# A layer with quantised weights: token-major, one pipeline of 8 units over five engines

## Time and profile before

| | |
|---|---|
| median of 3 runs | 2252.6 us (2238.38 to 2256.27) |
| profiled execution: its own time / span | 2238.47 us / 2236.3 us |
| granted TensorE clock, whole program | 0.914 |
| busy over the span: PE, DVE, ACT, POOL | 87%, 63%, 52%, 37% |
| stretch 567 to 600 us: busy PE, DVE, ACT, POOL | 12.68, 14.15, 16.15, 0 us; clock 0.60 |
| stretch 600 to 696 us: busy PE, DVE, ACT, POOL | 33.07, 56.72, 49.10, 0 us; clock 0.52 |

### The profile page before, as it was taken

One profiled execution on the slowest core, in us unless ns is written; L12 is line 12 of the kernel. 1 busy time (PEld: TensorE's weight loads), 2 busy tenths in 40 slices (PEclk: granted clock), 3 DMA queues, 4 the chain that ended last, 5 costly groups with the idle time before them and its releaser, 6 DMA issues. The chain is left out here.

```text
span 2236.3 us, 51051 instructions
## 1 busy us (share of the span) xinstructions
PE 1937.9 (87%) x20208; PEld 1377.7 (62%) x20208; DVE 1415.2 (63%) x2462; ACT 1161.3 (52%) x2407; POOL 825.1 (37%) x1071
## 2 busy tenths in 40 slices
PE   4888999967435899999999978799999989999786
PEld 2335787843123588888888863688778856633332
DVE  3645887864463567777777433688777766944434
ACT  3445555553454766666666435455555552056452
POOL 0002454510000566665666410476666640034200
PEclk8998999987555999999999989899999988989998
DMA  6000100100000310000000012344434420000100
GB/s 272 1 1 1 58 29 29 38 1 0 1 0 1 125 48 13 22 22 13 22 13 22 22 74 108 100 131 129 131 113 123 132 57 1 1 1 1 43 1 20
DMA packets 31952, 107.45 MB, mean 48 GB/s; under 512 B 9440, under 2 KB 9568, under 8 KB 30816
## 3 DMA queue, kind: packets, MB, share of 16 engines
q1 hardware_dynamic: 30624, 104.01, 14.0%
q10 hardware_dynamic: 1088, 0.13, 0.0%
HBM read 94.10 MB, written 10.03 MB: 47 GB/s over the span
## 5 line engine op out<-in xcount | busy, mean ns | idle before, releaser
L599 PE MATMUL bank<-yh,wl 128*128 128x512 f32 x640 | 253.9, 397 | 16.5 <-DVE yl L1214 6.8
L600 PE MATMUL bank<-yl,wh 128*128 128x512 f32 x640 | 252.3, 394 | 0.0
L601 PE MATMUL bank<-yh,wh 128*128 128x512 f32 x640 | 252.2, 394 | 0.0
L1781 DVE SCALAR_TENSOR_TENSOR big<-bank,pack,big 128x256 f32<-128x256 f32 (+2 forms) x384 | 182.2, 477 | 34.1 <-ACT mask L1703 17.0
L1267 DVE TENSOR_TENSOR hl<-bank,hh 128x512 fp32r<-128x512 f32 x192 | 132.8, 692 | 69.1 <-ACT hh L1204 59.6
L1702 ACT ACTIVATE big<-bank,pack 128x256 f32<-128x256 f32 x192 | 91.0, 474 | 133.9 <-PE bank L1537 133.1
L1204 ACT ACTIVATE hh<-bank 128x512 fp32r<-128x512 f32 x192 | 115.1, 599 | 76.0 <-DVE bank L1262 75.8
L599 PEld LDWEIGHTS bank<-yh,wl 128*128 128x128 f32 x640 | 122.1, 191 | 51.7 <-issue 16.2
L687 ACT ACTIVATE a<-bank,pack 128x512 f32<-128x512 f32 x128 | 88.4, 691 | 105.4 <-PE bank L601 105.4
L1262 DVE TENSOR_TENSOR bank<-bank,a 128x512 f32<-128x512 f32 x192 | 133.3, 694 | 8.2 <-POOL a L1143 1.4
L601 PEld LDWEIGHTS bank<-yh,wh 128*128 128x128 f32 x640 | 121.9, 190 | 26.2
(11 more groups left out here) (469 smaller groups left out, 4608.1 us busy)
## 6 DMA issues: line engine op xcount, KB each, us to landing
rep<-routing SPq DMA_DIRECT2D x64, 384.0 KB, 3.4
rep<-routing SPq DMA_DIRECT2D x64, 256.0 KB, 4.0
big<-in_big SPq DMA_DIRECT2D x1, 9216.0 KB, 25.7
rep<-routing SPq DMA_DIRECT2D x16, 512.0 KB, 3.5
gate<-big SPq DMA_DIRECT2D x32, 256.0 KB, 2.0
z<-gate SPq DMA_DIRECT2D x16, 512.0 KB, 3.4
rep<-routing SPq DMA_DIRECT2D x64, 128.0 KB, 3.4
big<-in_big SPq DMA_DIRECT2D x1, 6144.0 KB, 34.3
```

The costliest lines, as they stand in the source:

```text
L599: nc.tensor.matmul(out, pl, dh[:, cur], start=start, stop=False)
L600: nc.tensor.matmul(out, ph, dl[:, cur], start=False, stop=False)
L601: return nc.tensor.matmul(out, ph, dh[:, cur], start=False, stop=stop)
L1781: ins = nc.vector.scalar_tensor_tensor(out=d, in0=conv_in(i, back), scalar=weight(i, 3 - back), in1=d, op0=ALU.mult, op1=ALU.add)
```

The old body of `layer5` from the call of `norm` on is removed; what is added:

```diff
@@ -1,4 +1,5 @@
 
+import itertools
 from contextlib import ExitStack, contextmanager
...
-        crep, kbig, vbig, mxt, rec, minus = sb("crep", S), sb("kbig", S), sb("vbig", S), sb("mxt", T), sb("rec", S), sb("minus", P)
+        crep, kbig, vbig, mxt, rec, minus = p[1][:, S:2 * S], sb("kbig", S), sb("vbig", S), sb("mxt", T), sb("rec", S), sb("minus", P)
...
-    norm(nc, k, x, y, 1e-5, inner=(1e-8, k.w["L1_ffn_norm1_w"], None, a))
...
+    F, C, U, TU = 512, 4, NT // 2, 2
+    W = TU * P
+    w1, w2, gain, bias = k.w["L1_ffn_w1"], k.w["L1_ffn_w2"], k.w["L1_ffn_act_scale"], k.w["L1_ffn_act_bias"]
+    names = ("abs total scaled_w quantised centred squared weighted summed inv ratio inv2 rounded1 turned1 q1_copied up relu relu2 h sums log inv3 hw "
+             "rounded2 turned2 q2_copied down out back done chain")
+    with ExitStack() as mem, stage(nc, names) as (block, s):
         sb = lambda n, w_, dt=F32: mem.enter_context(nc.sbuf_tensor(f"{n}_{nc.next_id()}", [P, w_], dt))
-        q1w, q2w, tmp = sb("q1w", F, BF16), sb("q2w", F, BF16), sb("tmp", F)
+        q1w, q2w, tmp = sb("q1w", F, BF16), sb("q2w", F, BF16), [sb("tmp", F) for _ in range(2)]
         part, wmean, wscale = sb("part", 2), sb("wmean", 2), sb("wscale", 2)
-        with stage(nc, "abs summed total rounded chain") as (block, s):
-            @block.scalar
-            def _(act):
-                for j, w in enumerate((w1, w2)):
-                    after(act, s["abs"], j)
-                    nc.scalar.activation(tmp[:, :], w, ACT.Abs, accum_out=part[:, j:j + 1]).then_inc(s["abs"], 1)
-
-            @block.tensor
-            def _(pe):
-                pe.wait_ge(s["abs"], 2)
-                nc.tensor.matmul(k.ps[0][:, 0:2], k.ones, part[:, :], start=True, stop=True).then_inc(s["total"], 1)
-
-            @block.vector
-            def _(dve):
-                link = Chain(dve, s["chain"])
-                dve.wait_ge(s["total"], 1)
-                link(nc.vector.tensor_scalar(wmean[:, :], k.ps[0][:, 0:2], 1.0 / (D * F), 1e-5, ALU.mult, ALU.max))
-                link(nc.vector.reciprocal(wscale[:, :], wmean[:, :]))
-                for j, (w, q) in enumerate(((w1, q1w), (w2, q2w))):
-                    link(nc.vector.tensor_scalar(tmp[:, :], w, wscale[:, j:j + 1], MAGIC, ALU.mult, ALU.add))
-                    link(nc.vector.tensor_scalar(tmp[:, :], tmp[:, :], MAGIC, -1.0, ALU.subtract, ALU.max))
-                    link(nc.vector.tensor_scalar(q[:, :], tmp[:, :], 1.0, None, ALU.min))
-
-
-
-        top, sc, un = sb("top", 2 * NT), sb("sc", 2 * NT), sb("un", 2 * NT)
-        ss, r1 = sb("ss", NT), sb("r1", NT)
-        f1, q1, q1t, o = sb("f1", S), sb("q1", 2 * S, BF16), sb("q1t", 2 * S, BF16), sb("o", S)
-        q2, q2t = sb("q2", TB * F, BF16), sb("q2t", TB * F, BF16)
-        W = TB * F
-        r, h, hn = ([k.big[:, (2 * n + j) * W:(2 * n + j + 1) * W] for j in range(2)] for n in range(3))
-        tiles = lambda t: t.rearrange("p (t e) -> p t e", t=TB)
-        p_in, p_q, p_h, p_q2, p_o, p_back = k.ps[0], k.ps[2][:, 0:S // 2].bitcast(BF16), k.ps[3:5], k.ps[5:7], k.ps[7], k.ps[1]
-        names = ("turned quant1 q_turned q_copied up relu squared hidden sums log inv scaled_up rounded quant2 q2_turned q2_copied "
-                 "down scaled back added chain")
-        with stage(nc, names) as (block, s):
-            col = lambda t, j, i: t[:, j * NT + i:j * NT + i + 1]
-            four = lambda t, j, b: t[:, j * NT + b * TB:j * NT + (b + 1) * TB]
-            wide = lambda t, j, b: four(t, j, b).unsqueeze(2).broadcast_to([P, TB, P])
-
-            @block.tensor
-            def _(pe):
-                def turn(i):
-                    after(pe, s["quant1"], i)
-                    for t in range(TB):
-                        mm = nc.tensor.transpose(p_in[:, sl(t, P)], a[:, sl(i * TB + t, P)], k.ident)
-                    mm.then_inc(s["turned"], 1)
-
-                turn(0)
-                for i in range(B + 2):
-                    if i < B:
-                        pe.wait_ge(s["quant1"], i + 1)
-                        after(pe, s["q_copied"], i)
-                        for t in range(TB):
-                            mm = nc.tensor.transpose(p_q[:, sl(t, P)], q1[:, (i % 2) * S + t * P:][:, 0:P], k.ident_bf)
-                        mm.then_inc(s["q_turned"], 1)
-                        pe.wait_ge(s["q_copied"], i + 1)
-                        for t in range(TB):
-                            n = i * TB + t
-                            after(pe, s["relu"], n - 1)
-                            nc.tensor.matmul(p_h[n % 2][:, :], q1t[:, (i % 2) * S + t * P:][:, 0:P], q1w[:, :], start=True, stop=True).then_inc(s["up"], 1)
-                        if i < B - 1:
-                            turn(i + 1)
-                    if i >= 2:
-                        pe.wait_ge(s["scaled"], i - 1)
-                        after(pe, s["added"], i - 2)
-                        for t in range(TB):
-                            mm = nc.tensor.transpose(p_back[:, sl(t, P)], o[:, sl(t, P)], k.ident)
-                        mm.then_inc(s["back"], 1)
-                    if 1 <= i <= B:
-                        c = i - 1
-                        pe.wait_ge(s["quant2"], c + 1)
-                        for t in range(TB):
-                            if t % 2 == 0:
-                                after(pe, s["q2_copied"], 2 * c + t // 2 - 1)
-                            for j in range(C):
-                                mm = nc.tensor.transpose(p_q2[t // 2][:, :].bitcast(BF16)[:, (t % 2) * F + j * P:][:, 0:P],
-                                                         q2[:, t * F + j * P:][:, 0:P], k.ident_bf)
-                            if t % 2:
-                                mm.then_inc(s["q2_turned"], 1)
-                        after(pe, s["scaled"], c)
-                        for t in range(TB):
-                            pe.wait_ge(s["q2_copied"], 2 * c + t // 2 + 1)
-                            for j in range(C):
-                                mm = nc.tensor.matmul(p_o[:, sl(t, P)], q2t[:, t * F + j * P:][:, 0:P], q2w[:, sl(j, P)], start=j == 0, stop=j == C - 1)
-                        mm.then_inc(s["down"], 1)
-
-            @block.vector
-            def _(dve):
-                link = Chain(dve, s["chain"])
-
-                def scales(j, b):
-                    t, m, u = (four(n, j, b) for n in (top, sc, un))
-                    link(nc.vector.tensor_scalar(t, t, 1e-5, None, ALU.max))
-                    link(nc.vector.reciprocal(m, t))
-                    link(nc.vector.tensor_scalar(m, m, 127.0, None, ALU.mult))
-                    link(nc.vector.tensor_scalar(u, t, 1.0 / 127.0, wmean[:, j:j + 1], ALU.mult, ALU.mult))
-
-                def output(c):
-                    dve.wait_ge(s["down"], c + 1)
-                    nc.vector.tensor_tensor(tiles(o[:, :]), tiles(p_o[:, :]), wide(un, 1, c), ALU.mult).then_inc(s["scaled"], 1)
-                    dve.wait_ge(s["back"], c + 1)
-                    nc.vector.tensor_tensor(x[:, sl(c)], x[:, sl(c)], p_back[:, :], ALU.add).then_inc(s["added"], 1)
-
-                for i in range(B + 2):
-                    if 1 <= i <= B:
-                        c = i - 1
-                        dve.wait_ge(s["squared"], c + 1)
-                        nc.vector.tensor_scalar(h[c % 2], r[c % 2], k.w["L1_ffn_act_scale"], k.w["L1_ffn_act_bias"], ALU.mult, ALU.add).then_inc(s["hidden"], 1)
-                    if i < B:
-                        dve.wait_ge(s["turned"], i + 1)
-                        link(nc.vector.tensor_reduce(four(top, 0, i), tiles(p_in[:, :]), AX.X, ALU.max, apply_absolute_value=True))
-                        scales(0, i)
-                        link(nc.vector.tensor_tensor(tiles(f1[:, :]), tiles(p_in[:, :]), wide(sc, 0, i), ALU.mult))
-                        link(nc.vector.tensor_scalar(f1[:, :], f1[:, :], MAGIC, MAGIC - 128.0, ALU.add, ALU.max))
-                        after(dve, s["q_turned"], i - 1)
-                        nc.vector.tensor_scalar(q1[:, sl(i % 2)], f1[:, :], MAGIC + 127.0, MAGIC, ALU.min, ALU.subtract).then_inc(s["quant1"], 1)
-                    if i >= 2:
-                        output(i - 2)
-                    if 1 <= i <= B:
-                        c = i - 1
-                        dve.wait_ge(s["inv"], c + 1)
-                        dve.wait_ge(s["hidden"], c + 1)
-                        for t in range(TB):
-                            ins = nc.vector.scalar_tensor_tensor(out=hn[c % 2][:, sl(t, F)], in0=h[c % 2][:, sl(t, F)], scalar=r1[:, c * TB + t:c * TB + t + 1],
-                                                                 in1=k.w["L1_ffn_norm2_w"], op0=ALU.mult, op1=ALU.mult)
-                        link(ins)
-                        link(nc.vector.tensor_reduce(four(top, 1, c), tiles(hn[c % 2]), AX.X, ALU.max, apply_absolute_value=True))
-                        scales(1, c)
-                        for t in range(TB):
```

(308 more changed lines are left out.)

## The result

| | before | changed |
|---|---|---|
| median of 4 runs each | 2247.28 us | 2184.27 us (2174.98 to 2188.4) |
| ratio, 95% interval | | 0.9741 (0.969 to 0.9792) |
| span of the profiled execution | 2236.3 us | 2186.6 us |
| last store before the layer to its own last store | 126.8 us | 75.8 us |
| the same span without the layer | 2109.5 us | 2110.8 us |

The kernel is faster, by 58 us by the ratio (2247.28 x 0.0259; 47 to 70 us with its interval). In one profiled execution of each kernel the layer alone got 51.0 us shorter, and the rest of the program took 1.3 us more; so the two spans differ by 2236.3 - 2186.6 = 49.7 us.

A forecast was written before the change was run, and what follows sets the result against it. The old layer was taken as bound by hand-overs, with no engine full. About 14 us to the first relu, 43.4 for seven periods, 3 for scales and 14.5 at the end make 75 against 126.8 us: 2201 us, range 2186 to 2215.

The forecast's parts named there:

- bound by hand-overs: Layer before the change, 126.8 us: no engine fills it; ScalarE waits 28.4 us for VectorE, then TensorE 41.2 us for ScalarE.
- Until the first relu: Start of the layer: centring, two halves of sums, scales, first weights and first product take about 14 us.
- The last unit: End of the layer: 14.5 us from last relu to last store, since one unit's chain is not shortened.
- The units between: Main part of the layer: seven periods, 43.4 us, plus about 3 us for the second half of the tokens' scales.
- the second half of the scales: Inside the first units: VectorE's scales for the second half of the tokens add about 3 us.
- The period: Per unit of 256 tokens: three nearly level engines, with hand-overs, give 6.2 us; range 5.2 to 7.5 us.
- three engines at 5.2 to 5.4 us each: Work per unit of 256 tokens: GpSimd 5.2 us, VectorE 5.4 us, ScalarE 5.2 us, partly estimated.
- the strongest way to a slower kernel: VectorE and GpSimd disturb each other in SBUF: GpSimd products over 3.2 us, period 13 us, time near 2255 us.
- A GpSimd product: GpSimd's work per unit: four 128x512 products at 1.305 us each, 5.2 us together.
- A ScalarE pass: ScalarE's work per unit: four passes of 0.624 us, within an estimated total of 5.2 us.

## Why the prediction came out right, and where its steps were off

The forecast was 2201 us, in a range of 2186 to 2215, against a median of 2252.6 us before. The measured ratio of 0.9741 makes 2194 us of that, inside the range; the plain median of the changed kernel, 2184.27 us, lies 2 us below the range. The layer was forecast to lose 52 us and lost 51.

**Main cause of the outcome.** The layer fell from 126.8 to 75.8 us, while the rest of the program, taken together, stayed as it was (2109.5 and 2110.8 us). In the layer VectorE, the fullest engine, was idle for 56.2 us and is now for 9.9 us, while its busy time only went from 70.7 to 65.9 us. The overlap of small units is what makes this possible: with the same instructions, but each unit done to its end before the next, the layer took 140.4 us and the program 2255.8 us (one run). That is not the overlap's share of the 51 us, as the four batches of the kernel before overlapped in part too. The forecast said that no engine filled the layer and that the four batches were bound by hand-overs; this step holds: TensorE's wait ahead of the second turns fell from 41.2 to 20.5 us, and ScalarE's of 28.4 us ahead of the conversion pass is gone with the pass.

**Where the 51 us came from.** Three differences were measured one by one. With all first-norm statistics done ahead of the first unit, the changed layer still needs only 20.9 us to its first relu, where the kernel before needed 38.3: 17.3 us, for one number per token in place of replicated rows, no barriers, and no turn of the input, which were not separated from each other. Hiding the second half of these statistics inside the first units brings 2.8 us more. Clamps and conversion pass removed from the old kernel, in its old order, took its layer from 126.8 to 113.0 us: 13.9 us. The remaining 17 us are left by subtraction, if the parts add, for the finer overlap and the products on GpSimd. Of the latter, the product with the second gain moved back to VectorE cost the changed layer 5.0 us; the squares were not moved back, and the rest was not split.

**Until the first relu: forecast 14 us, measured 13.84.** Right in size; the forecast worked it out from no row.

**The last unit: forecast 14.5 us from its relu to the last store, measured 13.81.** Right within 0.7 us, and again from no row; the chain of one unit is not shortened by pipelining, and the last one stands alone.

**The units between: forecast seven periods of 6.2 us and 3 us for the second half of the scales, 46.4 us; measured 48.1.** Here the sum hit by luck, by two errors that nearly cancel. The period was too low: a full steady one is 6.9 us. And the surcharge was too high: the first three intervals between relus are 4.9, 7.0 and 9.3 us, 21.2 together, where three of 6.9 us would be 20.7. The work on the second half of the scales is not nothing (done ahead of the first unit, it took 4.3 us off this part), but the first interval has no second scales and rounding of an earlier unit to do, and that pays for it.

**The step that failed: the reason for the period.** The period is the time from one unit's relu to the next one's. The forecast took three engines at 5.2 to 5.4 us each, and put it at 6.2 us with the excess as hand-overs. But VectorE has no gap between relus in the steady units. Its own operations take 5.0 us of a full unit of 6.9, and 1.9 us are waits for GpSimd inside three operations on 128x2 numbers. With GpSimd's product left out these fell from 0.97 and 1.02 us to 0.16 and 0.23, and the interval between VectorE's relus to 5.2 us; with that product made twice VectorE's waits were 3.2 us a unit and the period 8.0 us, and its own work had not changed. The forecast knew this disturbance only as the strongest way to a slower kernel, in the form of GpSimd products that grow from 1.3 to over 3.2 us, a size that stands in no row. The disturbance exists, but it went the other way round: GpSimd's products stayed at 1.04 and 1.09 us, and VectorE paid. The Trainium skill states this rule in "SBUF — State Buffer", section "Who interferes with whom": GpSimd's only pair of SBUF ports is VectorE's second one, held by one of them for a whole instruction, and VectorE needs it for a two-input operation from SBUF or in a two-port mode. By that rule an operation on two numbers per partition waits for the rest of a product of 1.04 to 1.09 us, and the trace agrees: the small operations that wait end within 0.03 us of the end of a product.

**Two prices were off, without harm.** A GpSimd product was priced at 1.305 us from another layer, and it took 1.04 to 1.09; some other products of the same shape in the kernel before have a mean of 1.04 us too. A ScalarE pass was priced at 0.624 us from the pass that squares with no scale from a tile; with scale and bias read from tiles it took 0.80 us, 0.7 us more per unit over four of them. ScalarE is not the bound here, since it waits 0.7 to 1.0 us per unit for the turned values, but it is close: without GpSimd's product with the gain it worked with no gap at 5.6 us a unit, where the forecast had 5.2.

## What to carry to other kernels

When every engine is half idle, first add up one unit's work per engine: it gives a floor for the period after pipelining (5.2 to 5.4 us by the forecast against 6.9 here), and a lead-in and one whole unit's chain come on top. Before work goes to GpSimd to relieve VectorE, look at which of VectorE's SBUF operations will fall on it. What set the period here was VectorE's own work plus its waits: on the mean of four units 4.9 and 1.9 us make 6.7, and with GpSimd's product doubled 4.9 and 3.2 make 8.0. A rough mark ahead of a run, an estimate from these rows, is GpSimd's time plus that of VectorE's operations that can wait for it (small ones and roundings, 2.1 us): 6.3 us for 6.7 measured, and 8.4 for 8.0. It is no bound, as the two miss on different sides, and with GpSimd's product left out it gives 4.1 us, less than VectorE's own work. To judge a change to one layer of a long program, compare the layer's own stretch: the rest moved by up to 22 us between kernels that did not differ there.

## What the runs showed of the hardware

- VectorE's operations on 128x2 numbers of f32 took 0.16 to 0.23 us with GpSimd idle and up to 1.02 us with it busy, ending within 0.03 us of the end of a GpSimd product. A product of two tiles and a tensor_scalar waited, of 128x512 too (two roundings took up to 2.50 us in place of 0.88 with GpSimd's product made twice); a reduction from SBUF (1.21 us), a relu out of PSUM (1.28 us for two) and a reciprocal (0.17 us) did not.
- With identical instructions VectorE's busy time was 65.9 us in the overlapped layer and 54.3 us with the units in turn. A profile counts that waiting as busy: 87% of the layer's stretch looked like work, and 11.6 us of it was not.
- Either side can wait: VectorE's products of two 128x512 tiles took 2.59 us a pair in place of 1.29 when they came 0.44 us after GpSimd's squares began, and the squares 2.48 us in place of 2.04.
- An activation of 128x512 from SBUF took 0.62 us with no scale or bias from a tile and 0.80 us with both from tiles. The Trainium skill ("ScalarE: Activation LUTs", "What ACT_TABLE_LOAD costs") gives 93 ns for each such operand on top of 186 ns + 0.833 ns per element, which makes an estimate of 0.80 us for two; the trace agrees.
- The granted clock in the layer was 0.54 on average before, 0.64 in the changed kernel and 0.51 with the units in turn; what moves it was not tested. A turn of f32 values still took 0.43 us in most units. Near the end of the layer eight of them took 1.97 us in a stretch with a granted clock of 0.50 (1.2 GHz), and the next eight 1.09 us in one of 1.00 (2.4 GHz).
